# Graph network on eight cores: the root of batch 6 moved between the node ReLUs of batch 7, and two tiles summed straight into the aggregate

## What was changed

The last two tiles of the last batch, where it was one, have 2 couples, send ACT's sums directly to `agg`, and are subtracted by Pool's last instruction; the copy `save_firsts` of the last batch comes one tile earlier. Squares and root of batch 6 leave their place in batch 7's tiles (ahead of tile 124 on ACT) and follow the first node ReLU of batch 7. In the diff `LAST` is group (7,) and `LAST - 1` group (6,).

```diff
-COUPLES, LATE_COUPLES, END_COUPLES, MORE_FROM = 3, 4, 2, 4
+COUPLES, LATE_COUPLES, END_COUPLES, MORE_FROM, END = 3, 4, 2, 4, 2
...
         def couples(tile):
-            if tile == ALL - 1:
+            if tile >= ALL - END:
                 return END_COUPLES
...
-            return [(0, MORE_FROM, COUPLES), (MORE_FROM, TILES - 1, LATE_COUPLES)]
+            return [(0, MORE_FROM, COUPLES), (MORE_FROM, TILES - END, LATE_COUPLES)]
...
-            piece = (TILES - 1, TILES, END_COUPLES)
+            piece = (TILES - END, TILES, END_COUPLES)
...
-                    to = (agg if tile == ALL - 1 else first_sums)[:, b if tile == ALL - 1 else b % 2,
-                                                                  t * TJ + n:t * TJ + n + 1]
+                    to = (agg if tile >= ALL - END else first_sums)[:, b if tile >= ALL - END else b % 2,
+                                                                    t * TJ + n:t * TJ + n + 1]
...
-                    if b in ends and p == ACT_ROOT:
+                    if b in ends and p == ACT_ROOT and ends[b] < LAST - 1:
                         root(ends[b])
...
-                        if tile == ALL - 1:
+                        if tile == ALL - END:
                             save_firsts(B - 1)
                         sum_firsts(tile)
             node_relu(LAST, 0)
+            root(LAST - 1)
             node_relu(LAST, 1)
             root(LAST)
```

## What the kernel has to compute

```python
e_in = concat([x_i, x_j])                       # every pair of the 128 nodes of a graph, 2 x 64 features
node2edge = relu(e_in @ W_e1 + b_e1)            # 128 hidden
edge2edge = relu(node2edge @ W_e2 + b_e2)
out = einsum('bij,bijh->bjh', adj, edge2edge)   # weighted sum over i for every node j
out = relu(out @ W_n1 + b_n1)
out = relu(out @ W_n2 + b_n2)
out = concat([x, out]) @ W_out + b_out
result = layernorm(x + out)                     # over 64 features, eps 1e-5
```

## Baseline

| | us |
|---|---|
| median of 3 runs | 252.55 (251.51 to 253.43) |
| the profiled execution, its own time | 250.23 |
| its span, slowest of 8 cores | 248.4 (247.3 to 248.4) |
| busy in it: PE / DVE / ACT / Pool | 238.9 / 234.9 / 234.8 / 223.9 |
| mean granted TensorE clock | 0.988 to 0.993 of full speed |

### Profiler output for the unedited kernel

How to read it: one execution, slowest core, us unless ns; L and a number is a source line. 1 busy time by engine, 2 the same in 40 slices (tenths; PEclk the granted TensorE clock), 3 DMA queues, 4 the chain that set the end, 5 groups by cost and what they waited for, 6 DMA issues and landing times.

```text
span 248.4 us, 3846 instructions; the slowest of 8 cores (247.3 to 248.4 us)
## 1 busy us (share of the span) xinstructions
PE 238.9 (96%) x601; PEld 111.8 (45%) x601; DVE 234.9 (95%) x1314; ACT 234.8 (95%) x921; POOL 223.9 (90%) x77
## 2 busy tenths in 40 slices
PE   5999999999999999999999999999999999999962
PEld 2345444454445454444444445444444445444431
DVE  2999979999999999999999999999999999999981
ACT  5898998999999999999999999999999999999992
POOL 2999999999999999999999999999999999997000
PEclk9999999999999999999999999999999999999996
DMA  4999987999999999999999999999999999700000
GB/s 114 311 307 329 297 306 293 321 317 319 323 317 303 302 335 298 351 348 330 336 347 331 331 326 331 314 319 339 330 326 339 326 343 298 268 36 0 3 0 11
DMA packets 11587, 68.78 MB, mean 277 GB/s; under 512 B 2279, under 2 KB 2665, under 8 KB 3882
## 3 DMA queue, kind: packets, MB, share of 16 engines
q1 hardware_dynamic: 11562, 68.53, 84.9%
HBM read 68.26 MB, written 0.26 MB: 276 GB/s over the span
## 4 chain that ended last, share of the span: by engine, by line
POOL 82%; issue 13%; PE 1%; DMA 1%; ACT 1%; DVE 0%; POOLq 0%
POOL y_ring L272 81%; DMA first_pack<-pack 1%; POOL agg L256 1%; PE act_bank L496 0%; ACT node L351 0%; PE z_ps L577 0%; PE act_bank L568 0%; PE act_bank L564 0%; PE act_bank L497 0%; ACT first_vu L369 0%; DVE y_out L475 0%; POOL out_sb L277 0%; ACT z_ps L365 0%; POOLq L51 0%; ACT squares L360 0%
## 5 line engine op out<-in xcount | busy, mean ns | idle before, releaser
L533 PE MATMUL z_ps<-y_ring,edge_sb 128*128 128x512 f32 x510 | 225.1, 599 | 1.3 <-ACT y_ring L293 1.3
L272 POOL TENSOR_TENSOR y_ring<-vu 128x2048 f32<-128x2048 f32 x56 | 200.2, 3623 | 0.0
L445 DVE SCALAR_TENSOR_TENSOR prod<-z_ps,neg_b_e,adj_wide 128x256 f32<-128x256 f32 x394 | 169.4, 486 | 2.9 <-DMA adj_wide<-adj_t 1.8
L533 PEld LDWEIGHTS z_ps<-y_ring,edge_sb 128*128 128x128 f32 x510 | 97.3, 192 | 117.3 <-issue 99.8
L311 ACT ACTIVATE y_ring<-y_ring 128x2048 f32<-128x2048 f32 x62 | 120.4, 1942 | 0.9 <-POOL y_ring L272 0.7
L321 ACT ACTIVATE prod<-prod 128x128 f32<-128x128 f32 x394 | 108.1, 349 | 3.1 <-DVE z_ps L445 1.5
L321 ACT ACTIVATION_READ_ACCUMULATOR prod<-prod 128x1 f32 x394 | 79.0, 209 | 0.0
L445 DVE SCALAR_TENSOR_TENSOR z_ps<-z_ps,neg_b_e,adj_wide 128x128 f32<-128x128 f32 x236 | 74.4, 360 | 0.0
L445 DVE DVE_READ_ACCUMULATOR prod<-z_ps,neg_b_e,adj_wide 128x1 f32 x394 | 35.1, 89 | 0.0
L445 DVE DVE_READ_ACCUMULATOR z_ps<-z_ps,neg_b_e,adj_wide 128x1 f32 x236 | 34.7, 147 | 0.0
L272 POOL TENSOR_TENSOR y_ring<-first_vu 128x2048 f32<-128x2048 f32 x6 | 21.4, 3609 | 4.4 <-ACT first_vu L369 4.4
(11 more groups left out here) (65 smaller groups left out, 44.8 us busy)
## 6 DMA issues: line engine op xcount, KB each, us to landing
adj_wide<-adj_t SPq DMA_DIRECT2D x60, 1024.0 KB, 29.7
adj_wide<-adj_first SPq DMA_DIRECT2D x8, 512.0 KB, 10.4
adj_nat<-adj_n SPq DMA_DIRECT2D x1, 512.0 KB, 32.1
x_sb<-x_ones SPq DMA_DIRECT2D x1, 260.0 KB
out<-y_out SPq DMA_DIRECT2D x3, 64.0 KB, 23.7
node_sb<-node_pack SPq DMA_DIRECT2D x1, 161.0 KB, 22.9
first_pack<-pack SPq DMA_DIRECT2D x1, 97.5 KB
edge_sb<-edge_pack SPq DMA_DIRECT2D x1, 64.5 KB, 2.3
```

Of the source, the lines that this page charges most:

```text
L272: nc.gpsimd.tensor_tensor(y, each_v, each_u, ALU.add).then_inc(y_sum, 1)
L445: ins = nc.vector.scalar_tensor_tensor(out=prod[:, tile % P_RING, n:last + 1, :] if paired(tile, n) else e, in0=e, scalar=neg_b_e2[:], in1 ...
L533: nc.tensor.matmul(rows(z), w_e2, rows(y), start=True, stop=True).then_inc(z_ready, 1)
```

## Forecast, written ahead of the run

The prediction took the last batch's serial chain, entered late by ACT, as the bound. Product 1.10 us earlier, less 0.1 to 0.25 for the second ReLU, gave net 0.85 to 1.0 off 252.55: 251.6 us, 8 in 10 between 250.4 and 252.8.

## Timing with the edit

New time over old: 0.9949, so faster.

| | before | changed |
|---|---|---|
| median of 22 runs, us | 252.43 | 250.99 |
| ratio of the times, 95% interval | | 0.9949 [0.9924, 0.9973] |
| span of the profiled cores, us | 247.3 to 248.4 | 246.5 to 249.3 |

What follows compares the result with a forecast made beforehand.

Steps and rivals of the forecast that it cites:

- ACT's lag at the last tile bounds the end: Last batch's end: DVE finishes its edges at 240.76, but the aggregate's product waits for ACT and Pool until 242.28.
- The root taken off ACT, sized 0.82 us: ACT ahead of its last sums: squares and root of batch 6 take 236.96 to 237.78, 0.82 us, which the change removes there.
- Two sums fewer, sized 0.5 us: ACT at tile 126: two sums go, worth 0.5 us at 0.25 us between two sums.
- DVE would then be the last: End of edge work: DVE pays 0.27, ends at about 241.03; with 0.15 hand-over the product starts at 241.18, 1.10 us earlier.
- the root between the ReLUs delays the second ReLU by 0.1 to 0.25: Batch 7's node ReLUs: 0.57 us is free on ACT, root takes 0.64 to 0.82, delaying the second ReLU 0.1 to 0.25.
- the norm of batch 6 would be done 0.1 ahead of batch 7's squares: Final chain: batch 6's norm, 0.98 us, runs beside the last two products and ends some 0.1 before batch 7's squares need it.
- the strongest way to a slower kernel: Final chain: batch 6's root and norm both land there and stores pile up, 0.8 + 1.0 against 1.1 won, 253.2 us.

## Looking back

### Why the time fell inside the forecast's range, and which of its terms failed

The main cause of the gain is that ACT, which was the last engine to finish the edge work of the last batch, has less to do up to its last sum: squares and root of batch 6 ("the root" below) and two sums are gone from there. Counted from the second node ReLU of batch 6, mean of eight cores, ACT ended its last sum at 7.15 us before and at 6.17 after the change, and the product on the aggregate, which waits for it through Pool, moved with it from 7.57 to 6.59: 0.98 us. With the root moved alone it moved by 0.52, with the tiles' part alone by 0.46. The end of the last result moved from 11.83 to 10.66, 1.16 us; by the times of 22 runs each the kernel gained 1.29 us (0.7 to 1.9), 250.99 us against a forecast of 251.6 in a range of 250.4 to 252.8.

- **That ACT's lag at the last tile bounds the end.** Right. Each part of the change moved the aggregate's product by what it took off ACT, and the two add up to the whole.
- **The root taken off ACT, sized 0.82 us.** Wrong in size: 0.53. The 0.82 ran from the start of the squares' row (236.96) to the start of the next sum's row (237.78), but the squares' row starts while the sums ahead still run, until 237.34. From end to end, root and one sum of 0.26 take 0.79. Moving the root alone brought 0.52.
- **Two sums fewer, sized 0.5 us.** Near: 0.46, made of four sums of 0.26 that leave the stretch ahead of ACT's copy of the firsts and two more of 0.29 behind it. With the tiles' part alone the product on the aggregate came 0.46 earlier.
- **That DVE would then be the last, its end 0.27 later than before, and the product 0.15 behind it, 1.10 earlier.** This step failed: the product came 0.98 earlier. DVE did pay 0.20 for the four single sums (its end went from 6.03 to 6.23), but ACT, at 6.17, ends only 0.07 ahead of it, since the root was worth 0.3 less. Pool's subtraction and two hand-overs follow ACT: 0.42 from ACT's end to the product, so ACT and Pool still end last. A forecast of both paths, ACT's end + 0.42 and DVE's end + 0.15, with the root at 0.53, gives 7.15 - 0.53 - 0.46 + 0.42 = 6.58; measured 6.59.
- **That the root between the ReLUs delays the second ReLU by 0.1 to 0.25.** It doesn't. On core 0 of the changed kernel, at full clock, the root ends at 243.60 + 0.27 = 243.87 and the product that the ReLU waits for at 243.41 + 0.49 = 243.90. The ReLU starts 1.44 after the first product, as before.
- **That the norm of batch 6 would be done 0.1 ahead of batch 7's squares.** Missed by a little: on core 0 the norm ends 2.33 us after the product on the aggregate (its last step is 244.54 + 0.29 = 244.83, the product starts at 242.50), and the squares, which could start at 2.34, follow it by a hand-over of 0.09. So the norm is what they wait for. On cores at full clock they start 2.43 after the product in place of 2.34, 0.09 us given back. With the root ahead of both ReLUs the squares came at 2.34 again on the core at full clock. With the root behind both, the same wait grew to a whole us (product to end 5.02 against 4.07), and only 0.22 of the 1.16 us were left. That is part of what the forecast named as the strongest way to a slower kernel (root and norm of batch 6 both in the chain, and two stores that pile up). Here it stays at 0.09 because the root is early enough, and the stores cost nothing more: the time behind the last result tile is 1.9 us in both kernels.
- **A term that the forecast didn't have: the clock of the PE.** At full clock the kernel before needs 3.91 us from the product to the end; its mean was 4.26, as four of eight cores had fallen to 1.2 GHz by the second product (0.80 us in place of 0.49). Filling the PE's idle 1.6 us with products on zeros brought the mean to 3.94, with 0.49 on all eight. The changed kernel's PE waits, on core 0, 0.13 us in place of 1.59 ahead of the bias rows' product and then 1.03 in place of 0.45 ahead of the product on the aggregate, 1.16 in all in place of 2.04. It has six of eight at 0.49 in both of its profiles and a mean of 4.07 and 4.12, although full clock there is 4.00. So the clock gave some 0.35 - 0.07 = 0.28 us in its first profile and 0.35 - 0.12 = 0.23 in its second. The account of the first is 0.98 + 0.28 - 0.09 = 1.17, against 1.16 measured; it closes by the way the 0.28 was reckoned, and what was tested apart are its terms.

How much of the 0.28 the change earns and how much is chance stays open. The shorter idle is there, and idle is shown to matter; but of the two other kernels in which the PE waits as little, the one with the root behind both ReLUs had five of eight cores at full clock in the second product and the one with the root ahead of both had only four. With the root alone and with the tiles' part alone, where the PE idled 1.5 to 1.7 us in the two waits together, it was four of eight each.

That the forecast of 0.85 to 1.0 us comes near the measured 1.16 is in part luck, since its errors went both ways. The product on the aggregate was put 0.12 too early, because the path over ACT and Pool was left out, and the norm's 0.09 was put at nothing; against them stand a delay of the second ReLU of 0.1 to 0.25 that didn't come and a gain of the clock of 0.28 that wasn't in the sum.

### What to carry to other kernels

When work is taken off an engine whose rows overlap, size it from end to end of the instructions around it, less one undisturbed interval, and not from start to start. At the end of a kernel write down each path into the joining product with its own hand-overs, since an engine that now ends level with another may still be last by a hop through a third. Work moved into a wait of one engine must also be followed to what depends on it: between the ReLUs the root was free for ACT, and the norm that needs it cost 0.09 us; with the root one place further, behind the second ReLU, it cost about 1.0 us.

### What the runs showed of the hardware that was not expected

- A PE that waited 1.59 to 1.72 us at the end and then worked in products 0.45 us apart was granted 1.2 GHz in place of 2.4 on four of eight cores before the second node product ended; six bf16 products on zeros in that wait kept 2.4 GHz through it on all eight and shortened the mean end by 0.32 us (11.83 to 11.51).
- ACT's copy-and-sum of 128x128 is recorded with up to 0.64 us in a long row of them and comes every 0.26 us by the ends. Right behind the root in the kernel before, the same instruction is recorded with 0.29 us. The last ones, which write their sum directly to `agg` and not to PSUM, are recorded with 0.31 us and come every 0.29.
- The start of the second node ReLU of batch 6, mean of the cores, wandered by 2.1 us between profiles over the same instructions, while the stretch from there to the aggregate's product stayed within 0.07 us over the eight cores of each kernel, and repeated in its mean in the changed kernel's two profiles (6.59 and 6.59).
